# Attention sums moved from GpSimd and TensorE to VectorE, normalisations from VectorE to ScalarE

### What is the reference?

```python
# x, ctx: [16, 256, 512] float32; 32 heads of 8 rows; L = 512
def attention(k, v, q, ssm_kernel, D):            # k = v = ctx, q = layernorm(x)
    k_, v_, q_ = (t.reshape(16, 32, 8, 512) for t in (k, v, q))
    kv = einsum('bhil,bhjl->bijhl', k_, v_)
    y = irfft(rfft(kv, n=1024) * rfft(ssm_kernel, n=1024), n=1024)[..., :512]   # causal convolution
    out = y + kv * D[None, None, None, :, None]
    return einsum('bijhl,bhil->bjhl', out, q_)     # the sum over i: eight products
x = x + attention(ctx, ctx, layernorm(x), ssm_kernel, D)
x = x + ffn(layernorm(x))       # 8 routed experts, 2 per token, and a shared one
```

### What does the change do?

VectorE sums the eight products of each block by one strided reduction, and TensorE only transposes the sums. GpSimd's additions go. Both normalisations are computed by ScalarE as scale and bias, with the bias (minus mean times reciprocal deviation) drawn by VectorE in a one-element operation. The stage lists of VectorE and ScalarE are reordered to hold the new stages.

```diff
@@ GpSimd: the stage is removed
-            def add_halves(lbs):
...
                                  (1, rstd_of(0, q_moments, q_eps, q_rstd)),
-                                 (5, rstd_of(1, n_moments, n_eps, n_rstd)), (1, low), (2, add_halves((0, 1))),
-                                 (2, add_halves((2, 3)))], peeled=5)
+                                 (5, rstd_of(1, n_moments, n_eps, n_rstd)), (1, low)], peeled=5)
@@ TensorE
-            def sum_terms(pair, u):
+            def turn_sums(pair, u):
...
-                pe.wait_ge(halves_done, LB * (h + 1) + LB)
+                pe.wait_ge(red_done, LB * (h + 1) + 2 * LB)
                 for lb in range(LB):
-                    terms = FULL // 2 if lb in QUARTERED else FULL
-                    for k in range(terms):
-                        mm = pe.matmul(ps_sum[:, lb * P:(lb + 1) * P], halves[:, u, lb, k, :], ident[:, :],
-                                       start=(k == 0), stop=(k == terms - 1))
+                    mm = pe.transpose(ps_sum[:, lb * P:(lb + 1) * P], red[:, u, lb, :], ident[:, :])
                 mm.then_inc(summed, 1)
...
             run_skewed(pe, H, [(2, convolve((0, 1))), (0, turn_c), (6, turn_normed), (7, route_logits), (2, convolve((2, 3))),
-                               (1, q_stage), (3, sum_terms)])
+                               (1, q_stage), (3, turn_sums)])
@@ ScalarE
+            def norm_q(pair, u):
+                n = no(pair, u)
+                act.wait_ge(q_shift, n)
+
+                act.wait_ge(q_turned, n)
+                act.activation(qn[:, u, :], x_in[:, u, :], ACT.Identity, bias=shift[:, 0, u, :], scale=rstd[:, 0, u, :])\
+                   .then_inc(q_done, 1)
+
+            def norm_x2(pair, u):
...
+                act.activation(xn[:, u, :], x2[:, u, :], ACT.Identity, bias=shift[:, 1, u, :], scale=rstd[:, 1, u, :])\
+                   .then_inc(xn_done, 1)
...
-            run_skewed(act, H, [(0, backwards), (1, high), (0, extend_k), beside(act, split.high),
+            run_skewed(act, H, [(1, norm_q), (0, backwards), (1, high), (5, norm_x2), (0, extend_k), beside(act, split.high),
                                 (6, keep_turned), (1, extend_q)], peeled=5)
@@ VectorE
-            def norm_q(pair, u):
...
-            def norm_x2(pair, u):
...
+            def shift_of(which, rstd_done, user_done, shift_done):
+                def stage(pair, u):
+                    n = no(pair, u)
+                    dve.wait_ge(rstd_done, n)
+
+                    dve.wait_ge(user_done, n)
+                    dve.scalar_tensor_tensor(shift[:, which, u, :], moments[:, which, u, 0:1], -1.0, rstd[:, which, u, :],
+                                             ALU.mult, ALU.mult).then_inc(shift_done, 1)
+                return stage
...
+            def reduce(lbs):
+                def stage(pair, u):
+
+                    h = 2 * pair + u
+                    dve.wait_ge(summed, h + 1)
+                    for lb in lbs:
+                        dve.wait_ge(prods_done, LB * h + lb + 1 + LB + 2)
+                        dve.tensor_reduce(red[:, u, lb, :].rearrange("p (b j) -> p b j", j=HD),
+                                          prods[:, lb, :, :, :].rearrange("p b s j -> p b j s"), AX.X, ALU.add)\
+                           .then_inc(red_done, 1)
+                return stage
+
             run_skewed(dve, H, [(8, keep_logits), (1, products), beside(dve, split.scale_of), (2, weigh((0, 1))),
-                                (4, add_x), (0, read_x), (4, read_x2), (1, norm_q), (5, norm_x2), (2, weigh((2, 3))),
-                                (7, low_turned), beside(dve, split.peaks_of), beside(dve, split.low_of)], peeled=5)
+                                (4, add_x), (0, read_x), (2, reduce((0, 1))), (4, read_x2),
+                                (1, shift_of(0, q_rstd, q_done, q_shift)), (5, shift_of(1, n_rstd, xn_done, n_shift)),
+                                (2, weigh((2, 3))), (7, low_turned), (2, reduce((2, 3))), beside(dve, split.peaks_of), beside(dve, split.low_of)], peeled=5)
```

More of the change, by code:

```diff
@@ L372, in attention @@
     ROWS = LB * B
-    QUARTERED = [LB - 1]
     no = lambda pair, u: 2 * pair + u + 1
@@ L388, in attention @@
         prods = sb("prods", [P, LB, B, HD, HD])
-        halves = sb("halves", [P, 2, LB, FULL, B * HD])
+        red = sb("red", [P, 2, LB, B * HD])
         x2, xn = sb("x2", [P, 2, L]), sb("xn", [P, 2, L])
@@ L394, in attention @@
         var_eps, rstd = sb("var_eps", [P, 2, 2, 1]), sb("rstd", [P, 2, 2, 1])
+        shift = sb("shift", [P, 2, 2, 1])
         power = sb("power", [P, 1])
@@ L407, in attention @@
         kv_done, kv_hi_done, kv_lo_done = (sem(n) for n in ("kv", "kv_hi", "kv_lo"))
-        y_done, prods_done, halved, halves_done, summed = (sem(n) for n in ("y", "prods", "halved", "halves", "summed"))
+        y_done, prods_done, red_done, summed = (sem(n) for n in ("y", "prods", "red", "summed"))
+        q_shift, n_shift = sem("q_shift"), sem("n_shift")
         x2_done, xn_done, xn_turned, xnT_done, xT_lo_done = (sem(n) for n in ("x2", "xn", "xn_turned", "xnT", "xT_lo"))
@@ L497, in _ @@
             pool.sem_inc(kv_lo_done, 2)
-            pool.sem_inc(halves_done, LB)
             pool.wait_ge(zeroed, 2)
@@ L643, in _ @@
             act.sem_inc(c_rev_done, 2)
+            act.sem_inc(q_done, 2)
+            act.sem_inc(xn_done, 2)
             act.sem_inc(kext_done, 2)
@@ L653, in backwards @@
                    .then_inc(c_rev_done, 1)
+            def norm_q(pair, u):
[6 more added lines that the diff above has]
+                n = no(pair, u)
+                act.wait_ge(n_shift, n)
+                act.wait_ge(xn_turned, n)
+                act.wait_ge(xn_stored[u], 16 * pair + 16)
+                act.activation(xn[:, u, :], x2[:, u, :], ACT.Identity, bias=shift[:, 1, u, :], scale=rstd[:, 1, u, :])\
+                   .then_inc(xn_done, 1)
             def high(pair, u):
@@ L696, in _ @@
             dve.sem_inc(kv_done, 2)
-            dve.sem_inc(q_done, 2)
             dve.sem_inc(prods_done, LB + 2)
+            dve.sem_inc(red_done, 2 * LB)
             dve.sem_inc(x2_done, 2)
-            dve.sem_inc(xn_done, 2)
             dve.sem_inc(xT_lo_done, 2)
@@ L777, in stage @@
                         dve.wait_ge(y_done, m + 1 + 2 * LB)
-                        dve.wait_ge(halves_done, m + 1)
+                        dve.wait_ge(red_done, m + 1 + LB)
                         at = lambda a, off, outer, inner, dims: bass.AP(a.tensor, a.offset + off, [a.ap[0], [outer, 2], [inner, HB]] + dims)
```

### What does the profiler show before the change?

How to read it: one execution, slowest core, us unless ns; L and a number is a source line. 1 busy time by engine, 2 the same in 40 slices (tenths; PEclk the granted TensorE clock), 3 DMA queues, 4 the chain that set the end, 5 groups by cost and what they waited for, 6 DMA issues and landing times. The chain is left out here.

```text
span 1600.7 us, 31862 instructions
## 1 busy us (share of the span) xinstructions
PE 1349.1 (84%) x9052; PEld 1004.4 (63%) x9053; DVE 1063.9 (66%) x2140; ACT 561.9 (35%) x989; POOL 666.3 (42%) x566
## 2 busy tenths in 40 slices
PE   1666788898888894379999998799999999997897
PEld 1666788898888894245555554466666666664454
DVE  2887899899999894566776666344444444443687
ACT  2122233333333321133343343244444444443222
POOL 3766699889999992123333332000000000000563
PEclk9787899899998997589999999899999999999899
DMA  4233456556565552445555655222222222222997
GB/s 142 84 116 85 120 151 168 140 159 169 139 165 155 156 138 91 141 151 193 192 192 194 192 195 173 67 84 87 79 85 85 79 87 84 79 88 74 304 319 246
DMA packets 110212, 225.78 MB, mean 141 GB/s; under 512 B 13664, under 2 KB 13664, under 8 KB 110176
## 3 DMA queue, kind: packets, MB, share of 16 engines
q1 hardware_dynamic: 94016, 170.16, 35.6%
q0 software_dynamic: 16160, 55.19, 10.2%
HBM read 130.76 MB, written 94.54 MB: 141 GB/s over the span
## 5 line engine op out<-in xcount | busy, mean ns | idle before, releaser
L598 PE MATMUL a_ps_y<-a_kv_hi,a_toep_hi 128*128 128x288 f32 x640 | 217.4, 340 | 102.1 <-DVE a_prods L794 52.9
L994 POOL DMA_INDIRECT l_g<-y_sorted,slots x64 | 64.3, 1005 | 526.8 <-POOLq L823 485.8
L1015 PE MATMUL e_ps_gu<-gu_hi,e_xT 128*128 x1152 | 282.3, 314 | 0.0
L598 PE MATMUL a_ps_y<-a_kv_lo,a_toep_hi 128*128 128x288 f32 x640 | 209.5, 327 | 0.0
L598 PEld LDWEIGHTS a_ps_y<-a_kv_hi,a_toep_hi 128*128 128x128 f32 x640 | 140.8, 220 | 109.5 <-issue 97.3
L598 PE MATMUL a_ps_y<-a_kv_hi,a_toep_lo 128*128 128x288 f32 x640 | 209.0, 326 | 0.0
L1015 PE MATMUL s_ps_gu<-shared_gu_hi,s_xT 128*128 128x352 f16 x768 | 190.5, 317 | 11.0 <-DMA s_xT<-xT_rows 11.0
L532 POOL TENSOR_TENSOR a_halves<-a_prods 128x512 f32<-128x512 f32 x128 | 185.7, 1464 | 11.3 <-DVE a_prods L794 9.9
L1015 PE MATMUL e_ps_gu<-gu_lo,e_xT 128*128 x576 | 180.6, 314 | 0.0
L518 POOL TENSOR_TENSOR a_kv_lo<-a_kv,a_kv_hi 128x2304 fp32r<-128x2304 f32 x32 | 164.3, 5135 | 22.0 <-ACT a_kv_hi L660 20.5
L1122 DVE SCALAR_TENSOR_TENSOR e_hid<-e_ps_gu,scales,e_gated 128x352 f32<-128x352 f32 x72 | 42.1, 584 | 172.2 <-PE e_ps_gu L1015 172.2
(11 more groups left out here) (182 smaller groups left out, 2744.6 us busy)
## 6 DMA issues: line engine op xcount, KB each, us to landing
x_sorted<-a_zero SPq DMA_DIRECT2D x72, 256.0 KB, 5.8
e_x<-x_sorted SPq DMA_DIRECT2D x72, 256.0 KB, 2.7
y_sorted<-e_y SPq DMA_DIRECT2D x72, 256.0 KB, 2.0
a_c_in<-in_ctx SPq DMA_DIRECT2D x32, 256.0 KB, 6.7
a_x_in<-in_x SPq DMA_DIRECT2D x32, 256.0 KB, 6.5
a_toep_hi<-kpad SPq DMA_DIRECT2D x32, 256.0 KB, 5.4
a_toep_lo<-kpad SPq DMA_DIRECT2D x32, 256.0 KB, 7.0
a_x_again<-in_x SPq DMA_DIRECT2D x32, 256.0 KB, 3.5
```

The costliest lines, as they stand in the source:

```text
L598: mm = pe.matmul(out, w[:, u, t], m[:, u, r, :].rearrange("p b n -> p (b n)"), start=(ib == 0 and k == 0), stop=(ib == lb and k == 2))
L994: pool.indirect_dma_start(out=g[:, m % SL, k, :], out_offset=None, in_=y_dram[:, :], in_offset=bass.IndirectOffsetOnAxis(ap=slots[:, k, t: ...
L1015: mm = pe.matmul(out, xT[:, x_slot(w), a, kb, :], b[:, bass.ds(e, 1), kb, k * F:(k + 1) * F].rearrange("p a f -> p (a f)"), start=(kb == 0 ...
```

### How fast was the old version?

| what | value |
|---|---|
| median of three runs | 1597.39 us |
| profiled execution's span | 1600.7 us |
| PE, DVE, ACT, POOL busy over the span | 84%, 66%, 35%, 42% |
| the same, 350 to 450 us (attention), per 100 us | 84.9, 97.0, 32.3, 92.0 us |
| PE busy and granted clock, 50 to 150 us | 67.6 us, 0.82 |
| PE busy and granted clock, 350 to 450 us | 84.9 us, 0.96 |
| ACT copy of 128x512 (`a_c_rev`), mean, 250 to 400 us | 632 ns |
| DVE large channel product (`a_kv`, 128x2048): mean over the kernel, earliest one | 3101 ns, 2.28 us |

### What happened to the run time?

Change in run time: +24.3%.

The changed kernel took 1983.51 us (median of four runs, 1981.99 to 1985.42), against 1597.14 us before: a ratio of 1.2427, with a 95% interval from 1.2403 to 1.2451. It is 386 us slower.

A forecast was written before the change was run, and what follows sets the result against it. VectorE's order of work was taken as the bound; a new loop of waits was to lengthen its 16.61 us turn to about 26 us, 250 us over some 22 steady and nine early turns: 1,845 us, between 1,780 and 1,910.

The forecast's parts named there:

- the loop between the engines: ScalarE's query normalisation waits for VectorE's late shift, holding back reversal, TensorE's transposes and VectorE's blocks 2 and 3; a turn becomes about 26 us.
- The step that failed first: On VectorE, four reductions of 1,024 elements, priced by a contiguous one of 1.208 us, were to add about 4.8 us.
- nearly neutral on VectorE: VectorE's work per turn, normalisations out and reductions and shifts in, was to be about 17 us against 16.61 us.
- the size of the wait: VectorE was to stand still about 5.5 us from the shift to block 2's convolution, and 1.8 us more for block 3.
- block 3's wait: Block 3's 24 matmuls on TensorE, 3.1 us, were to outlast block 2's weighing of 1.3 us: 1.8 us of waiting.
- The clock term: TensorE, idle a good ten us per turn, was to run at a lower granted clock, 0.82 on average: another 1.5 us.
- The early turns: Some nine early turns, already slow, were to lengthen by about 6 us each, against about 9 us for 22 steady ones.
- The rival's time: If ScalarE's wait spares TensorE's transposes, turns fall to 16.3 us, the kernel to near 1,588 us; chances: faster 0.05, same 0.02.
- The time that VectorE got back: GpSimd, freed of its additions, might give VectorE back up to 1 us per turn in the large product.

### Why was the prediction wrong, and what of it was right?

The prediction was 1,845 us (1,780 to 1,910), the measured time 1,983.5 us: the direction and the mechanism held, the size was 248 us where 386 were measured. Two terms of its sum were too small, the price of a strided reduction and the effect of TensorE's clock on the wait.

**Main cause: the loop between the engines, as forecast.** The prediction said that ScalarE's query normalisation, now first in its list, waits for a shift that VectorE draws late, that the reversal of the next context head stands behind it, and that TensorE and so VectorE's products of blocks 2 and 3 wait for that reversal. VectorE stood still for 9.32 and 2.15 us per turn there, 11.5 of the 14.1 us by which a turn grew (16.6 to 30.7 us). With only the two normalisations placed behind the reversal and the context extension in ScalarE's list, these waits vanished, the turn fell from 30.7 to 19.5 us and the time from 1983.5 to 1677.4 us: 306 of the 386 us. With the normalisations alone moved, and the sums left on GpSimd and TensorE, the kernel took 1798.3 us against 1599.7 before, with waits of 9.16 and 1.76 us. The loop does not need the new sums.

**The step that failed first: the price of a reduction.** "Four reductions of 1,024 elements ... about 4.8 us" was taken from a reduction that reads its elements side by side, 1.208 us. The new ones read elements 32 bytes apart and took 1.98 us, 7.7 us per turn. With the same reductions reading in storage order, which adds other products than the reference does, they took 1.209 us and the kernel 1883.3 us, 100 us less and inside the predicted range. So the statement that the change is "nearly neutral on VectorE", about 17 us of work per turn, was wrong: VectorE's turn without the waits was 19.2 us, and with the loop opened 19.5. The Trainium skill, in "Vector Engine (DVE) Microarchitecture Reference", section 5.2 on measured streams, says that a port keeps its full rate only where its elements come in adjacent pairs, and gives 1.73 ns per column for one source hopping at every element against 1.054 with all contiguous. The trace agrees in kind: the strided reduction took 0.75 ns more per element ((1.981 − 1.209) us over 1,024).

**The second: the size of the wait.** Predicted were 5.5 us before block 2, 1.8 before block 3 and 1.5 for a lower clock, 8.8 in all; 11.5 were measured. From the shift's start through the two ScalarE passes to the transposes it took 1.66 us, near the forecast; block 3's wait was 2.15. The clock term was mis-sized. The prediction took the average clock of early turns (0.82), but after TensorE's pause of 15.8 us the granted clock was 0.50 for the whole stretch that VectorE waits for: from the transposes to the convolution of block 2 it took 3.32 us instead of 1.68, and block 2 itself 4.7 instead of 2.4, about 3.9 us more where 1.5 were forecast. When TensorE was given idle matmuls in the pause, its clock stayed at 1.00 and the same stretch, from the transposes to VectorE's start on block 2, took 4.35 instead of 8.03 us; that kernel as a whole was slower, 2256.8 us, because the idle matmuls themselves took 26.8 us per turn, so what the clock costs the whole kernel was not measured. The Trainium skill, in "TensorE: Matmul & The Clock Gate", Part 1, describes a gate with these two levels that follows how busy the array has been. The trace agrees, with 0.24 us per convolution matmul right after the pause and 0.13 later.

**The early turns** were forecast at 6 us each; from the second head's product to the tenth's, eight turns, the loss was 73.7 us (176.7 us before, 250.4 after), about 9 us each.

**The rival's time.** If ScalarE's new wait held nothing back, the prediction said, a turn would be VectorE's sum alone, down to 16.3 us, and the kernel would end near 1,588 us. Its own terms (16.61 − 4.12 + 4.8 + 0.3 − 1) give 16.6, no gain. Without the wait the kernel took 1677.4 us, because of the strided reading; with both costs taken away it took 1606.5 us, 0.6% above the kernel before, and why it is not lower stays open. The time that VectorE got back once GpSimd's additions were gone was real: the large product of the context channels fell from 3.27 to 2.28 us, the 1 us allowed, and the small one behind it from 0.95 to 0.41 us, which the sum had left out.

### What carries over to other kernels?

When a stage moves to another in-order engine, write down for its new list what stands behind it, and follow each of those to the engine that releases the moved stage: a wait placed at the head of a list makes everything behind it depend on it, even work that had run ahead freely. Price a strided operation by a row with the same stride, and a burst of matmuls after a pause by rows that were measured after a pause, not by an average. When every engine is idle part of the time in a stretch that became longer, look for such a ring (here 527, 516 and 316 us of waits on three engines in a circle); moving the late stage down its list can open it.

### What did the runs show that had not been expected?

In the kernel before, VectorE's normalisations were long because GpSimd was working beside them. Beside GpSimd's running subtraction and additions they took 2.79 and 1.48 us; with the sums moved off GpSimd and the normalisations left on VectorE, where no long GpSimd operation runs beside them any more, they took 0.55 and 0.54 us. The large channel product, with two inputs in SBUF, fell from 3.27 to 2.28 us likewise, and stayed at 3.28 us in the kernel that moved the normalisations alone and kept GpSimd's additions, while products that read PSUM took 0.68 us with and without GpSimd's additions beside them. The Trainium skill, in "GPSIMD Engine Reference", section 1, says that GpSimd's SBUF interfaces are shared with VectorE, with contention for VectorE's two-port modes and for operations with two SBUF inputs. The rows of the products agree; for the normalisations, which read one tensor, no row shows the mode they ran in. So once the sums had left GpSimd, moving the normalisations to ScalarE was worth only 16 us (1693.8 with them on VectorE, 1677.4 with them late in ScalarE's list), not the 4.1 us per turn that the rows before suggest.
